# Two cross attentions and their experts: context centred inside the first experts, second values made inside the second attention's first maxima, maxima jobs spread over a tile

## The chip, the cores and the metric

One NeuronCore of a Trainium2 chip runs the whole program; the other seven do nothing. The metric is the time of one execution on the device in microseconds. The kernel before has a median of 3225.78 us over 3 runs (3225.57 to 3232.21). The profile comes from one further execution, with a time of its own. TensorE does the matmuls, VectorE (DVE) the reductions and additions, ScalarE (ACT) the exponentials and copies, GpSimd (POOL) some casts, and SyncE (SP) issues most DMAs.

## The reference, cut to what matters

```python
x = x + tanh(g_xattn[0]) * cross0(layernorm(x), ctx)     # 16 heads of 8, 1024 queries, 6404 keys
x = x + tanh(g_ffn[0])   * moe0(layernorm(x))            # 8 experts, 128 -> 512 -> 128, gelu, biases
x = x + tanh(g_xattn[1]) * cross1(layernorm(x), ctx)     # 8 heads of 64, masked keys, bias on the output
x = x + tanh(g_ffn[1])   * block1(layernorm(x))          # causal self attention, then 8 experts with a capacity

def cross(x, ctx, mask):
    q, k, v = x @ Wq, ctx @ Wk, ctx @ Wv                 # split into heads
    sim  = where(mask, q @ k.T * scale, -max)
    return (softmax(sim) @ v) @ Wo
```

`x` is 1024 tokens by 128, `ctx` 6404 rows by 96, all float32. The kernel takes a row's largest score before it forms the exponentials, and in the second cross attention it works with centred keys: the mean of the valid context rows is subtracted from every row first, which leaves the softmax as it was.

## The kernel before, in words

The program is a row of blocks, and between two blocks all engines meet. In order: the start (first keys and values), attention 0, its projection, a normalization, a gate, the first experts, a normalization, the queries of attention 1, the context block of attention 1, attention 1, its projection, and then the self attention and the second experts.

A score tile holds 128 keys; 6404 keys are 51 tiles. Each attention has eight units (a group of heads and one half of 512 queries) of 51 tiles, 408 tiles in all. For each tile TensorE makes the scores (`score`, L679 in attention 0, L1506 and L1509 in attention 1), ScalarE takes the exponential (L810, L1635), and one tile later TensorE multiplies the result with the values (`weigh`, L691, L1523). In attention 1 VectorE also adds the exponentials up (`add_up`, L1594).

Between these tiles runs a second stream, a written list `JOBS`. It prepares the row maxima of the *next* unit: a job is one or two bf16 matmuls of 493 keys into a PSUM bank (L667, L1489), and one VectorE reduction over them (L776, L1575). Two bank groups take turns, of two banks and of one, so jobs hold two and one maxima in turn, and a job's matmul waits until the reduction of the job two before it is done (`pe.wait_ge(maxed, k - 1)`). In attention 1 the list has three more kinds: `key` (a float32 matmul of 512 keys, L1479; ScalarE rounds it, L1618; VectorE takes the rest, L1572; GpSimd makes the bf16 copy, L1654), `shift` (a transpose of the maxima) and `total` (the sums' reciprocals). Which jobs stand in which tile is fixed by a formula in attention 0 and by the table `until` in attention 1. TensorE and VectorE follow these orders strictly.

- In attention 0 the jobs stand after the score of either pair of heads, none stands behind `weigh`. There are 971 reductions in the job list, over some 354 tiles; the last 54 tiles have none.
- In attention 1 all jobs of a tile stand between its `score` and its `weigh` (on VectorE: before its `add_up`). Before the first tile stands the prelude: the 13 key chunks of the first pair of heads and the 104 maxima of the first unit.

The context block (`context1_block`, L1212 to L1351) stands between the queries and attention 1. It loads the context, transposes it, makes the values of all heads (L1299, two matmuls of 512 columns a tile, 51 tiles), copies them out (L1328) and stores them to DRAM (L1256). Beside that VectorE sums the valid rows (L1338, L1339), takes the mean, subtracts it and masks the result (L1345, L1346), TensorE transposes the centred rows (L1285) and VectorE keeps them (L1350). Attention 1 then loads the values of the first pair of heads back from DRAM (L1647).

The first experts (`experts_block` with the tag `e0`, L1029 on) go expert by expert: up (L1093), gelu (L1121), and one expert later down (L1082) and the weighted sum on VectorE (L1144). Before the first sum the biases are added (L1099 to L1133).

Of the kernel before, what the change touches and what calls it, by code (L numbers as in the profile page):

```python
# [7 lines left out]
F32 = mybir.dt.float32  # L8
# [10 lines left out]
P = 128  # L19
N = 1024  # L20
# [62 lines left out]
class Mem:  # L83


    def __init__(self, nc):
        self.nc, self.stack, self.sems = nc, ExitStack(), []

    def sb(self, name, shape, dt=F32):
        return self.stack.enter_context(self.nc.sbuf_tensor(name, shape, dt))  # L90
# [480 lines left out]
def attention0_block(nc, A, T):  # L571
# [72 lines left out]
    STEPS = 2 * TILES  # L644
    LAST = STEPS - 2 * KT - 6

    with nc.Block() as block:
        @block.tensor
        def _(pe):
# [75 lines left out]
            done = 0  # L725
            while done < LEAD:
                max_job(done)
                done += 1
            for T0 in range(TILES):
# [3 lines left out]
                for b in range(2):  # L733
                    score(T0, b)
                    while done < min(len(JOBS), LEAD + (2 * T0 + b + 1) * (len(JOBS) - LEAD) // LAST):
                        max_job(done)
                        done += 1
                if T0 >= 1:
                    weigh(T0 - 1)
            weigh(TILES - 1)  # L740
# [90 lines left out]
def project_block(nc, tag, A, T, Oraw, wo, out, base, factor):  # L831
# [19 lines left out]
    with nc.Block() as block:  # L851
        @block.sync
        def _(sp):
# [3 lines left out]
            for j in range(GH):  # L857
                sp.dma_start(wox[32 * j:32 * j + HD0, :, :],
                             wo.rearrange("(g j d) n -> j d g n", j=GH, d=HD0)[j]).then_inc(loaded, 16)

        @block.gpsimd
        def _(pool):
            nc.gpsimd.memset(wox[:], 0.0).then_inc(zeroed, 1)

# [164 lines left out]
def experts_block(nc, tag, A, T, xT, comb, w1, b1, w2, b2, F, func, out, base, factor, add):  # L1029

    E = 8
# [6 lines left out]
    tot = m.sb(f"{tag}_tot", [P, NT, D])  # L1038
# [18 lines left out]
    own = m.sem(f"{tag}_vector_chain")  # L1057
    with nc.Block() as block:
        @block.sync
        def _(sp):  # L1060
            if b1 is not None:
                sp.dma_start(b1r[:], b1.rearrange("e (c p) -> (e c) p", p=P)).then_inc(bl, 16)
                sp.dma_start(b2s[:], b2).then_inc(bl, 16)
# [3 lines left out]

        @block.tensor
        def _(pe):
            if b1 is not None:  # L1070
                pe.wait_ge(bl, 32)
                nc.tensor.transpose(bp[:, 0, 0:E * C], b1r[:], T["ident"][0:E * C, 0:E * C]).then_inc(b1t, 1)

            def down(e):
                pe.wait_ge(acted, C * (e + 1))
                for b in range(2):
                    if e >= 1 or b1 is not None:

                        pe.wait_ge(added, 2 * (e - 1) + b + 1 + (2 if b1 is not None else 0))
# [6 lines left out]
            for e in range(E):  # L1086
# [9 lines left out]
                if e == 0 and b1 is not None:  # L1096
# [1038 lines left out]
```

## Time and profile before

| | |
|---|---|
| median of 3 runs | 3225.78 us |
| the profiled execution, its own time | 3228.08 us |
| its span, first to last instruction | 3226.3 us |
| mean granted TensorE clock | 0.885 |
| busy TensorE / VectorE / ScalarE / GpSimd | 81% / 71% / 49% / 2% |
| attention 0, first maxima to last tile | about 96 to 1249 us |
| first experts | about 1305 to 1432 us |
| context block | 1455.6 to 1532 us |
| prelude of attention 1 | 1532 to 1628 us |
| tiles of attention 1 | 1628 to 2717 us |

How to read it: the span is cut into stages by when a line's first and last instruction ran. Within a stage a row of a view gives either one instruction (its start, its length, in brackets how long its engine sat idle before it and who ended that) or a sum over many. Several identical instructions in a row are merged (`x8`). The granted clock is 1.00 at 2.4 GHz and 0.50 at 1.2 GHz; a mean between the two is a mix in time.

### The profile page before, as it was taken

The numbers are of one execution on the slowest core, as the hardware profiler recorded it, in microseconds if no ns is written. First come the engines' busy times: TensorE is split into PE (matmuls) and PEld (weight loads), VectorE is DVE, ScalarE is ACT, GpSimd is POOL, SyncE is SP. The second block draws the span as 40 slices with busy tenths as digits, with TensorE's granted clock in tenths as the row PEclk, the third lists the DMA queues.
The fourth block names the chain that finished last, engine by engine and source line by source line (L and its number), as shares of the span: only waits on it lengthen the run. The fifth ranks groups of instructions, "written<-read, shape, count | busy, mean of one in ns | idle before, by whom it ended". The sixth has DMA issues, their size and how long they took to land. (4 is left out here: it accounts for less than half of the span.)

```text
span 3226.3 us, 39147 instructions
## 1 busy us (share of the span) xinstructions
PE 2618.9 (81%) x15252; PEld 880.7 (27%) x15252; DVE 2302.9 (71%) x3129; ACT 1586.8 (49%) x1698; POOL 77.7 (2%) x118
## 2 busy tenths in 40 slices
PE   5678888888888887787799999899999997279817
PEld 3111111111111112563133333333333333122215
DVE  4988888888888811124788899789888964345373
ACT  3857767777677795224034444344444443223402
POOL 2000000000000000000100000000000000000000
PEclk7589999999999998899589999999999998557758
DMA  7300000000000000105100000000000000100001
GB/s 163 96 1 1 1 1 1 1 1 1 1 1 1 1 1 10 53 6 199 42 1 1 21 25 1 4 21 25 4 21 25 1 7 34 44 22 1 10 0 33
DMA packets 42182, 71.32 MB, mean 22 GB/s; under 512 B 7951, under 2 KB 27898, under 8 KB 40240
## 3 DMA queue, kind: packets, MB, share of 16 engines
q1 hardware_dynamic: 38320, 50.12, 5.0%
q0 software_dynamic: 3104, 17.38, 1.8%
q8 instruction: 123, 2.02, 0.3%
q10 hardware_dynamic: 576, 1.33, 0.2%
q14 instruction: 59, 0.48, 0.1%
HBM read 45.43 MB, written 23.29 MB: 21 GB/s over the span
## 5 line engine op out<-in xcount | busy, mean ns | idle before, releaser
L776 DVE TENSOR_REDUCE cmax<-bank 128x1 f32<-128x493 f32 (+1 forms) x973 | 845.2, 920 | 124.7 <-PE bank L667 123.5
L810 ACT ACTIVATE probs<-bank 128x1024 f32<-128x1024 f32 (+1 forms) x816 | 788.4, 1021 | 295.9 <-PE bank L679 295.0
L1635 ACT ACTIVATE probs<-scores,pen 128x1024 f32<-128x1024 f32 (+1 forms) x408 | 454.4, 1114 | 575.2 <-PE scores L1509 557.2
L1594 DVE TENSOR_TENSOR sums<-sums,probs 128x1024 f32<-128x1024 f32 (+1 forms) x400 | 487.0, 1217 | 49.8 <-ACT probs L1635 46.5
L1575 DVE TENSOR_REDUCE cmax<-maxps 128x1 f32<-128x493 f32 (+1 forms) x682 | 503.6, 776 | 21.3 <-PE maxps L1489 17.7
L667 PE MATMUL bank<-K,Q 50*128 50x493 bf16 x1456 | 366.3, 383 | 147.9 <-DVE cmax L776 147.9
L1523 PE MATMUL acc<-probs,Vs 128*64 128x512 f32 (+1 forms) x1632 | 445.8, 625 | 0.8 <-ACT probs L1635 0.8
L691 PE MATMUL bank<-probs,V 128*9 128x512 f32 (+1 forms) x3264 | 439.6, 611 | 3.6 <-ACT Oraw L789 3.1
L679 PE MATMUL bank<-Q,K 50*128 50x512 bf16 (+1 forms) x1632 | 342.5, 391 | 11.3 <-ACT probs L810 7.8
L1489 PE MATMUL maxps<-k,q 64*128 64x493 bf16 x832 | 183.2, 399 | 41.3 <-DVE cmax L1575 29.8
L1506 PE MATMUL scores<-qH,kH 64*128 64x512 f32 x816 | 207.0, 503 | 2.6 <-DMA shift<-negmT 2.6
L679 PEld LDWEIGHTS bank<-Q,K 50*128 50x128 bf16 (+1 forms) x1632 | 83.3, 94 | 417.3 <-ACT probs L810 365.4
L667 PEld LDWEIGHTS bank<-K,Q 50*128 50x128 bf16 x1456 | 100.8, 95 | 349.1 <-DVE cmax L776 323.3
L1506 PEld LDWEIGHTS scores<-qH,kH 64*128 64x128 f32 x816 | 77.2, 185 | 338.0 <-ACT probs L1635 160.7
L1506 PE MATMUL scores<-qH,kL 64*128 64x512 f32 x816 | 163.9, 397 | 0.0
L1506 PE MATMUL scores<-qL,kH 64*128 64x512 f32 x816 | 163.4, 395 | 0.0
L1509 PE MATMUL scores<-shift,ones 64*128 64x512 bf16 x816 | 161.2, 390 | 0.0
L1955 DVE TENSOR_REDUCE cmax<-maxps 128x1 f32<-128x512 f32 (+2 forms) x192 | 99.4, 554 | 67.0 <-PE maxps L1876 46.4
L1964 ACT ACTIVATE probs<-scores 128x1024 f32<-128x1024 f32 (+3 forms) x96 | 76.0, 810 | 110.0 <-PE scores L1893 87.6
L1523 PEld LDWEIGHTS acc<-probs,Vs 128*64 128x64 f32 (+1 forms) x1632 | 82.0, 135 | 154.7 <-issue 151.0
L889 DVE RECIPROCAL o_inv<-o_sums 128x512 f32<-128x512 f32 x2 | 6.7, 3358 | 155.3 <-PE o_sums L870 155.3
L1144 DVE SCALAR_TENSOR_TENSOR e_acc<-e_yp,comb,e_acc 128x128 f32<-128x128 f32 x120 | 33.8, 344 | 117.1 <-PE e_yp L1082 117.1
(269 smaller groups left out, 2133.3 us busy)
## 6 DMA issues: line engine op xcount, KB each, us to landing
v_dram<-vb SPq DMA_DIRECT2D x12, 1024.0 KB, 4.1
K<-k_parts_dram SPq DMA_DIRECT2D x36, 200.1 KB
Vs<-v_dram POOLq DMA_DIRECT2D x4, 1664.0 KB, 6.7
Vs<-v_dram POOLq DMA_DIRECT2D x4, 1600.0 KB, 6.6
e_w<-in_L_ffn_w SPq DMA_DIRECT2D x16, 256.0 KB, 5.9
ctx_sb<-in_ctx SPq DMA_DIRECT2D x1, 2400.0 KB
ctx_sb<-in_ctx SPq DMA_DIRECT2D x12, 192.0 KB, 3.7
k_parts_dram<-k_parts SPq DMA_DIRECT2D x6, 384.0 KB, 7.4
```

What stands on the lines that cost most here:

```text
L667: ins = nc.tensor.matmul(mp[:, bank_of(k) + n - n0, 0:MW], Q2[r, 2 * g + b, q0:q0 + P], K2[r, 2 * g + b, k0:k0 + MW], start=True, stop=True)
L679: ins = nc.tensor.matmul(sp2[0:kn, n % 2, i, :], K2[r, pr, t * P:t * P + kn], Q2[r, pr, q0:q0 + HALF], start=True, stop=True)
L691: ins = nc.tensor.matmul(acc[32 * j:32 * j + VW, :], V[0:kn, t, 4 * (u // 2) + j, :], probs[0:kn, T0 % 2, j, :], start=(t == 0), stop=(t = ...
L776: nc.vector.tensor_reduce(cmax[:, u % 2, n:n + w], mp[:, bank_of(k):bank_of(k) + w, 0:MW], AX.X, ALU.max).then_inc(maxed, 1)
L810: nc.scalar.activation(probs[0:kn, T0 % 2, 2 * b:2 * b + 2, :], sp2[0:kn, n % 2, :, :], ACT.Exp, scale=scale).then_inc(probs_ready, 1)
L1489: ins = nc.tensor.matmul(mp[:, b + n - n0, 0:MW], q16[r, p, q0:q0 + P], k16[r, k0:k0 + MW], start=True, stop=True)
L1506: nc.tensor.matmul(sp2[:, T0 % 2, i, :], c[r, k], x[r, p, q], start=(n == 0), stop=False)
L1509: ins = nc.tensor.matmul(sp2[:, T0 % 2, i, :], ones1[r, :], shift1[r, u % 2, :], start=False, stop=True)
L1523: ins = nc.tensor.matmul(acc[HD1 * i:HD1 * i + HD1, :], Vs[0:kn, t, HD1 * i:HD1 * i + HD1], probs[0:kn, T0 % PROBS, i, :], start=(t == 0), ...
L1575: nc.vector.tensor_reduce(cmax[:, u % 2, n:n + w], mp[:, b:b + w, 0:MW], AX.X, ALU.max).then_inc(maxed, 1)
L1594: ins = nc.vector.tensor_tensor(sums[0:kn], sums[0:kn], pr, ALU.add)
L1635: nc.scalar.activation(probs[0:kn, T0 % PROBS, :, :], sp2[0:kn, T0 % 2, :, :], ACT.Exp, bias=T["pen"][0:kn, 1, t:t + 1], scale=scale).then ...
```

## The change

The context block is gone. Its parts go to three places.

1. The whole context is loaded in the projection block of attention 0, on SP's queue behind that block's own weights.
2. Summing, mean, subtraction, masking and the transposes of the centred rows stand in the block of the first experts (`experts0_block`): on VectorE the sums ahead of everything, the mean and the subtraction ahead of the first expert's weighted sum, the masking behind it; on TensorE one group of four transposes behind each up-projection from the fourth expert on.
3. Transposes of the plain context, the values and their copies stand in the prelude of attention 1, spread over its jobs (`values_by`). Of the values, ScalarE writes the first pair of heads directly where attention 1 reads them; the other three pairs go to DRAM as before. The context is loaded a second time for this, in chunks.

And in both attentions the jobs are placed otherwise. In attention 0 there are three places in a tile, the third behind `weigh`. In attention 1 half of a tile's jobs (rounded down) stand ahead of `weigh` and `add_up`, the others behind; and a job of two maxima is no longer cut to one to meet a tile's goal.

```diff
 # attention 0
-    STEPS = 2 * TILES
-    LAST = STEPS - 2 * KT - 6
+    LAST = 3 * (TILES - KT) - 9
...
+            def max_jobs(done, step):
+                stop = min(len(JOBS), LEAD + step * (len(JOBS) - LEAD) // LAST)
+                while done < stop:
+                    max_job(done)
+                    done += 1
+                return done
...
                 for b in range(2):
                     score(T0, b)
-                    while done < min(len(JOBS), LEAD + (2 * T0 + b + 1) * (len(JOBS) - LEAD) // LAST):
-                        max_job(done)
-                        done += 1
+                    done = max_jobs(done, 3 * T0 + b + 1)
                 if T0 >= 1:
                     weigh(T0 - 1)
+                done = max_jobs(done, 3 * T0 + 3)
 # projection of attention 0, SP
+            if ctx_sb is not None:
+                sp.wait_ge(zeroed, 2)
+                sp.dma_start(ctx_sb[:, 0:KF, :], A["ctx"][0, 0:KF * P, :].rearrange("(p t) d -> p t d", t=KF)).then_inc(T["ctx_loaded"], 16)
+                sp.dma_start(ctx_sb[0:TAIL, KF, :], A["ctx"][0, KF * P:CTX, :]).then_inc(T["ctx_loaded"], 16)
 # first experts, TensorE
+            def centred_transposes(k):
+                pe.wait_ge(centred, 1)
+                if k >= 2:
+                    pe.wait_ge(ckept, k - 1)
+                for t, n in tiles_of(k):
+                    o = (t - 4 * k) * P
+                    last = nc.tensor.transpose(bp[0:CD, k % 2, o:o + P], cen[:, t, :], T["ident"][:])
+                last.then_inc(ctransposed, 1)
...
+                if centred_chunk(e, c) is not None:
+                    centred_transposes(centred_chunk(e, c))
 # first experts, VectorE
+            dve.wait_ge(T["ctx_loaded"], 32)
+            chain.link(nc.vector.tensor_tensor(cen[:], ctx_sb[:], keys, ALU.mult))
+            nc.vector.tensor_reduce(total[:, CD:CD + 1], mask, AX.X, ALU.add)
+            chain.link(nc.vector.tensor_reduce(total[:, 0:CD], cen[:].rearrange("p t d -> p d t"), AX.X, ALU.add))
...
+            chain.link(nc.vector.tensor_tensor(cen[:], ctx_sb[:], mean[:].unsqueeze(1).broadcast_to([P, KT, CD]), ALU.subtract))
...
+                if e == 0:
+                    nc.vector.tensor_tensor(cen[:], cen[:], keys, ALU.mult).then_inc(centred, 1)
 # attention 1, the list and its places
-    def maxima(u, n, stop):
-        while n < stop:
-            w = min(2 - len(JOBS) % 2, stop - n)
+    def maxima(u, n, stop, end):
+        w = min(2 - len(JOBS) % 2, end - n)
+        while n < stop and n + w <= stop:
...
+    def values_by(k):
+        return min(KT, max(0, k - 1) * KT // (prelude - 8))
...
+    for T0 in range(TILES):
+        start = until[T0 - 1] if T0 else prelude
+        total_here = T0 >= KT and T0 % KT == 1
+        first.append(until[T0] if total_here else start + (until[T0] - start) // 2)
 # attention 1, TensorE, prelude and tiles
             while done < prelude:
                 job(done)
+                for t in range(values_by(done), values_by(done + 1)):
+                    values(t)
                 done += 1
+            pe.wait_ge(vcopied, KT)
...
                 score(T0)
-                while done < until[T0]:
+                while done < first[T0]:
                     job(done)
                     done += 1
                 if T0 >= 1:
                     weigh(T0 - 1)
+                while done < until[T0]:
+                    job(done)
+                    done += 1
 # attention 1, ScalarE, a tile of values
+                act.wait_ge(valued, t + 1)
+                nc.scalar.activation(Vs[0:n, t, :], v[:, 0:P], ACT.Copy)
+                nc.scalar.activation(later[0:n, c % 2, :, t % 4 * P:t % 4 * P + P],
+                                     v[:, P:H1 * HD1].rearrange("p (h d) -> p h d", d=P), ACT.Copy).then_inc(vcopied, 1)
```

The order of TensorE's instructions shows what moves. First attention 0, where `bank<-K,Q` are the maxima of jobs, `bank<-Q,K` the scores and `bank<-probs,V` the `weigh`. Two tiles and a half of the kernel before:

```order
L691 MATMUL bank<-probs,V 9x512 x4
L679 MATMUL bank<-Q,K 128x512 x2
L667 MATMUL bank<-K,Q 128x493 x2
L679 MATMUL bank<-Q,K 128x512 x2
L667 MATMUL bank<-K,Q 128x493 x3
L691 MATMUL bank<-probs,V 9x512 x4
L679 MATMUL bank<-Q,K 128x512 x2
L667 MATMUL bank<-K,Q 128x493
L679 MATMUL bank<-Q,K 128x512 x2
L667 MATMUL bank<-K,Q 128x493 x2
L691 MATMUL bank<-probs,V 9x512 x4
```

The same place in the changed kernel:

```order
L690 MATMUL bank<-probs,V 9x512 x4
L666 MATMUL bank<-K,Q 128x493 x2
L678 MATMUL bank<-Q,K 128x512 x2
L666 MATMUL bank<-K,Q 128x493
L678 MATMUL bank<-Q,K 128x512 x2
L666 MATMUL bank<-K,Q 128x493 x2
L690 MATMUL bank<-probs,V 9x512 x4
L666 MATMUL bank<-K,Q 128x493
L678 MATMUL bank<-Q,K 128x512 x2
L666 MATMUL bank<-K,Q 128x493 x2
```

Two jobs never follow one another directly any more; the third of a tile has moved behind `weigh`.

Second, the prelude of attention 1. Before, TensorE has only keys (`ctxTc,wk`) and maxima (`k,q`) there:

```order
L1479 MATMUL maxps<-ctxTc,wk 128x512
L1489 MATMUL maxps<-k,q 128x493 x8
L1479 MATMUL maxps<-ctxTc,wk 128x512
L1489 MATMUL maxps<-k,q 128x493 x8
L1479 MATMUL maxps<-ctxTc,wk 128x512
```

In the changed kernel the values (`wv,O_stage`) and the transposes of the context (`ident,ctx_rows`) stand between them:

```order
L1508 MATMUL maxps<-ctxTc,wk 128x512
L1518 MATMUL maxps<-k,q 128x493 x2
L1578 MATMUL scores<-wv,O_stage 128x512
L1518 MATMUL maxps<-k,q 128x493
L1578 MATMUL scores<-wv,O_stage 128x512
L1518 MATMUL maxps<-k,q 128x493 x2
L1578 MATMUL scores<-wv,O_stage 128x512
L1518 MATMUL maxps<-k,q 128x493 x3
L1564 MATMUL scores<-ident,ctx_rows 96x128 x4
L1578 MATMUL scores<-wv,O_stage 128x512
L1508 MATMUL maxps<-ctxTc,wk 128x512
```

Between two key chunks there stand now four or five values and one group of four transposes.

Third, a tile of attention 1 that makes keys for the next pair of heads, in the changed kernel (`probs,Vs` is the `weigh`):

```order
L1538 MATMUL scores<-shift,ones 128x512 x2
L1518 MATMUL maxps<-k,q 128x493 x2
L1553 MATMUL scores<-probs,Vs 64x512 x2
L1518 MATMUL maxps<-k,q 128x493
L1508 MATMUL maxps<-ctxTc,wk 128x512
```

Before, the two maxima and the key matmul all stood ahead of that `weigh`.

## Rows read from the trace of the kernel before

**Rows 1.** Windows: start:end us, length, busy (x) per engine, PEclk, DMA share, GB/s.

```profile
330.00:440.00 110.00, 92.62 (x672) 20.40 (x669) 98.50 (x114) 80.00 (x83) 0.00 (x0) 1.00 0.00 1
1335.00:1433.00 98.00, 94.76 (x576) 71.56 (x574) 19.30 (x65) 26.72 (x24) 0.00 (x0) 1.00 0.00 1
1560.00:1600.00 40.00, 28.41 (x59) 5.89 (x57) 29.86 (x34) 3.04 (x6) 3.06 (x5) 0.50 0.00 0
```

**Rows 2.** Windows of line L691 alone: TensorE, weight loads, PEclk, DMA.

```profile
330.00:440.00 110.00, 43.34 (x336) 4.99 (x336) 1.00 0.00 1
```

**Rows 3.** Timeline, TensorE, attention 0: start, length, line, operation [idle before <-releaser].

```profile
606.49 0.38 PE L667 MATMUL bank<-K,Q 50*128 50x493 bf16 x2 [0.86 <-DVE cmax L776]
606.80 1.05 PE L691 MATMUL bank<-probs,V 128*9 128x512 f32 x8
607.78 0.60 PE L679 MATMUL bank<-Q,K 50*128 50x512 bf16 x3
608.01 0.37 PE L667 MATMUL bank<-K,Q 50*128 50x493 bf16 x1
```

**Rows 4.** Page, part 5, group of L776; then the timeline of VectorE.

```profile
L776 DVE TENSOR_REDUCE cmax<-bank 128x1 f32<-128x493 f32 (+1 forms) x973 | 845.2, 920 | 124.7 <-PE bank L667 123.5
...
600.23 1.18 DVE L776 TENSOR_REDUCE cmax<-bank 128x2 f32<-128x986 f32 x1 [0.16 <-PE bank L667]
...
605.24 2.86 DVE L776 TENSOR_REDUCE cmax<-bank 128x2 f32<-128x986 f32 x3 [0.32 <-PE bank L667]
608.42 2.34 DVE L776 TENSOR_REDUCE cmax<-bank 128x1 f32<-128x493 f32 x3 [0.32 <-PE bank L667]
```

**Rows 5.** Timeline, TensorE, attention 0 at the lower clock.

```profile
877.02 1.89 PE L691 MATMUL bank<-probs,V 128*9 128x512 f32 x8
...
881.15 1.89 PE L691 MATMUL bank<-probs,V 128*9 128x512 f32 x8
```

**Rows 6.** Timeline, the context block and its ends.

```profile
1455.57 0.18 POOL L1263 MEMSET ctx_sb<- 128x96 f32 x1 [0.79 <-POOLq L102]
...
1518.46 3.70 PE L1299 MATMUL v_ps<-wv,ctxT 96*128 96x512 f32 x8
1522.00 1.04 PE L1285 MATMUL ctx_cp<-ident,ctx_centred 128*96 128x128 f32 x8
...
1532.18 3.78 PE L1479 MATMUL maxps<-ctxTc,wk 96*128 96x512 f32 x4 [6.01 <-DVE ones_col L1597]
```

**Rows 7.** Timeline, VectorE, first experts and context block.

```profile
1321.01 1.21 DVE L1130 COPY e_combT<-e_bp 8x1024 f32<-8x1024 f32 x1 [16.53 <-PE e_bp L1099]
...
1468.14 5.26 DVE L1338 TENSOR_TENSOR ctx_centred<-ctx_sb,mf 128x4896 f32<-128x4896 f32 x1 [13.31 <-DMA ctx_sb<-in_ctx]
...
1473.44 8.66 DVE L1339 TENSOR_REDUCE ctx_total<-ctx_centred 128x96 f32<-128x4896 f32 x1
```

**Rows 8.** Timeline, TensorE and VectorE, prelude of attention 1 and its end.

```profile
1540.99 2.08 PE L1479 MATMUL maxps<-ctxTc,wk 96*128 96x512 f32 x2
...
1543.81 0.69 DVE L1572 TENSOR_TENSOR kL<-maxps,kH 128x512 fp32r<-128x512 f32 x1 [1.56 <-ACT kH L1618]
1544.41 4.93 DVE L1575 TENSOR_REDUCE cmax<-maxps 128x2 f32<-128x986 f32 x5
...
1548.10 2.08 PE L1479 MATMUL maxps<-ctxTc,wk 96*128 96x512 f32 x2
...
1628.39 0.80 PE L1506 MATMUL scores<-qH,kH 64*128 64x512 f32 x2 [2.65 <-DMA shift<-negmT]
```

**Rows 9.** Timeline, TensorE, tiles of attention 1, the last with a key job.

```profile
2062.64 1.08 PE L1523 MATMUL acc<-probs,Vs 128*64 128x512 f32 x4
...
2064.98 1.08 PE L1523 MATMUL acc<-probs,Vs 128*64 128x512 f32 x4
...
2068.17 1.12 PE L1479 MATMUL maxps<-ctxTc,wk 96*128 96x512 f32 x2 [0.77 <-DVE cmax L1575]
2069.22 1.08 PE L1523 MATMUL acc<-probs,Vs 128*64 128x512 f32 x4
```

More of the change, by code:

```diff
@@ L1057, in experts_block, with centred_chunk @@
     own = m.sem(f"{tag}_vector_chain")
+    cen = m.sb("ctx1_centred", [P, KT, CD])
+    total = m.sb("ctx1_total", [P, CD + 1])
+    mean = m.sb("ctx1_mean", [P, CD])
+    count = m.sb("ctx1_count", [P, 2])
+    ones = m.sb("ctx1_ones", [P, P])
+    onesr = m.sem("c1_ones")
+    totalled = m.sem("c1_totalled")
+    spread = m.sem("c1_spread")
+    centred = m.sem("c1_centred")
+    ctransposed = m.sem("c1_centred_transposed")
+    ckept = m.sem("c1_centred_kept")
+    mask = T["mf"][:, 1, :]
+    keys = mask.unsqueeze(2).broadcast_to([P, KT, CD])
+    FIRST_E = 3
+    def centred_chunk(e, c):
+        n = C * (e - FIRST_E) + c
+        return n if 0 <= n < NC else None
     with nc.Block() as block:
@@ L1104, in _ @@
                     last.then_inc(biased, 1)
+                    pe.wait_ge(totalled, 1)
+                    pe.wait_ge(onesr, 1)
+                    nc.tensor.matmul(bp[:, 0, 0:CD + 1], ones[:], total[:], start=True, stop=True).then_inc(spread, 1)
                 if e >= 1:
@@ L1395, in attention1_block @@
     own = m.sem("a1_vector_chain")
+    ctx_loaded = [m.sem(f"a1_ctx_loaded{i}") for i in range(CTX_RING)]
+    wv_loaded = m.sem("a1_wv_loaded")
+    transposed = m.sem("a1_ctx_transposed")
+    ctxT_ready = m.sem("a1_ctxT_ready")
+    valued = m.sem("a1_valued")
+    vcopied = m.sem("a1_values_copied")
+    v_stored = [m.sem(f"a1_values_stored{i}") for i in range(2)]
     def key_tile(t):
@@ L1526, in weigh, with transposes, values @@
                 ins.then_inc(weighed, 1)
+            def transposes(c):
+                if c >= 2:
+                    pe.wait_ge(ctxT_ready, c - 1)
+                pe.wait_ge(ctx_loaded[c % CTX_RING], 16 * (c // CTX_RING + 1) + (16 if c == NC - 1 else 0))
+                for t, n in tiles_of(c):
+                    o = (t - 4 * c) * P
+                    last = nc.tensor.transpose(bank[0:CD, c % 2, o:o + n], ctx_sb[0:n, c % CTX_RING, t - 4 * c, :], T["ident"][0:n, 0:n])
+                last.then_inc(transposed, 1)
+            def values(t):
+                c, n, o = t // 4, key_tile(t), t % 4 * P
+                if t == 0:
+                    pe.wait_ge(wv_loaded, 16)
+                    transposes(0)
+                if t % 4 == 0:
+                    if c + 1 < NC:
+                        transposes(c + 1)
+                    pe.wait_ge(ctxT_ready, c + 1)
+                if t >= 3:
+                    pe.wait_ge(vcopied, t - 2)
+                nc.tensor.matmul(bank[0:n, 2 + t % 3, :], ctxT[:, c % 2, o:o + n], wv[:], start=True, stop=True).then_inc(valued, 1)
             pe.wait_ge(ones_ready, 1)
@@ L1602, in _ @@
             for T0 in range(TILES):
-                while done < until[T0]:
+                while done < first[T0]:
                     job(done)
@@ L1607, in _ @@
                     add_up(T0 - 1)
+                while done < until[T0]:
+                    job(done)
+                    done += 1
             add_up(TILES - 1)
```

371 lines of the change are left out of this document (191 added, 180 removed).

## The prediction

> **What bounds the kernel now.** I read the page's slices first, then windows by stage, then the timeline of one stretch in each stage, TensorE and VectorE side by side. The median of the runs is 3225.78 us, the profiled execution took 3228.08; the sum below is made against that execution and then lowered by the 2.3 between them.
>
> Attention 0 is bound by neither engine alone. In a quiet stretch TensorE is busy 92.6 of 110 us and VectorE 98.5, at a granted clock of 1.00 [rows 1]; 336 weigh matmuls at 8 a tile are 42 tiles, so a tile takes 2.62 us [rows 2]. TensorE's gap stands ahead of the second job behind the second score (0.86 us, until a reduction ends), VectorE's behind `weigh` (0.32 us, until a maximum arrives) [rows 3, 4]. The reader sees two engines that wait for each other in turn.
>
> The first experts are bound by TensorE, 94.8 of 98 us, with VectorE at 19.3 [rows 1]. The context block lasts from 1455.57 to the first matmul of attention 1 at 1532.18 [rows 6]. The prelude behind it takes 96.2 us to 1628.39 [rows 6, 8]; TensorE is busy 28.4 of 40 us there, at a granted clock of 0.50 [rows 1], so it works at 1.2 GHz and still has gaps, and VectorE waits 1.56 us for each key chunk [rows 8]. In the tiles of attention 1 the two engines are nearly even: ordinary tiles follow each other in 2.34 us, and a tile with a key job takes 4.24, of which TensorE stands 0.77 [rows 9].
>
> **The change part by part.**
>
> *The context block goes.* Its 76.6 us end with a meeting of the engines that attention 1 needs anyway; of this some 0.2 stay between a block's start and its first matmul [rows 6]. Term: -76.4 (bounds -78 and -74).
>
> *The first experts grow.* TensorE has no gap there, so what it gets is paid in full: 51 transposes at 1.04/8 = 0.13 us [rows 6] are 6.6, and the spread of the sums about 0.4 more. On VectorE, idle for 16.53 us before the copy at 1321.01 [rows 7], now stand the product (5.26) and the sum (8.66) [rows 7]: 13.9, with a small sum 14.1, so the copy still comes in time with 2.4 less the start of the block, about 1 us, to spare. Mean, subtraction and masking fall into its idle time, 80% of the stage [rows 1]. The context is loaded behind the projection's weights, two blocks ahead of its use. If the cover were gone (context late, or VectorE later than reckoned), TensorE would stand behind the copy for up to those 14.1 us. Term: +7.0 (bounds +6 and +21, most likely near the low one).
>
> *The prelude takes the values.* Each of its 12 intervals between key chunks gets 4.25 values of two matmuls each; four values take 3.54 us up to the next row [rows 6], 0.88 each, so 3.8, and four transposes, 0.5. TensorE's own work there is 28.4/40 of a 7.11 us interval [rows 1, 8], 5.05 us at 1.2 GHz, about 2.5 at 2.4 GHz. What the clock does decides. At 1.2 GHz TensorE would have 5.05 + 2 x 4.3 = 13.7 us of work per interval and no gap, where it now has gaps; in the context block the same matmuls, without gaps, run at 2.4 GHz. So I take 2.4 GHz, behind the first few microseconds. Then TensorE has 6.8 us an interval and VectorE 4.93 + 0.69 and a wait for the rounded key, which shrinks with the key matmul from 2.08 to about 1 us. The interval comes out between 6.1 (VectorE's 5.6 and half a microsecond) and 7.6 (TensorE with a stall of 0.8); I take 6.9. Twelve are 83 in place of 85; a cold start with values in it adds 4 or so. ScalarE's two copies a tile have 3 pairs of heads to store, and one to keep; they end ahead of the last eight jobs, which no value follows, and hide the last store. Term: +2 (bounds -8 and +16).
>
> *Attention 0, jobs in three places.* By rows: a job's reduction starts 0.41 us behind its issue (608.01 to 608.42), lasts 0.92 on the mean, and a job that waits issues 0.07 behind the end of the reduction it waits for (605.24 + 1.18 to 606.49) [rows 3, 4]; `weigh` starts 0.31 behind that job, and 0.98 later TensorE is free (606.80 to 607.78) [rows 3]. The long tile of before is this loop: 0.41 + 1.18 + 0.07 + 0.31 + 0.98 + 0.23 for the score = 3.18. With a job directly behind `weigh`, which frees the job behind the second score, the loop of a tile with three jobs is 0.41 + 0.92 + 0.07 + 0.31 + 0.98 = 2.69; the score falls out of it. A tile with two jobs is TensorE's work alone, about 1.95 (two scores, two jobs, weigh: 0.46 + 0.52 + 0.98). There are 11 jobs in four tiles (971 over 354): 3 x 2.69 + 1.95 = 10.0 in place of 4 x 2.62 = 10.48. Term: 354/4 x -0.46, rounded with the joins of units left alone: -36. Bounds: 0, if `weigh` and the next issue simply keep the two engines in step as now; -113 if nine tenths of VectorE's 124.7 us of idle time [rows 4] went. The loop is nearer to the first.
>
> *Attention 1, jobs on both sides of weigh.* A key job now follows `weigh`, so the reduction it waits for has had a microsecond more; the 0.77 us of 39 key jobs [rows 9] are 30, of which I take two thirds, since VectorE, which had add_up waiting behind the key, is as full as TensorE. With the joins, -26. Against it: matmuls of one maximum that stood in pairs now stand alone. A lone one costs TensorE 0.23 (607.78 to 608.01 for its like) [rows 3]. Per tile 2.2 maxima were 1.25 such slots and are 1.5 now: 0.05 x 331 tiles = +16. Term: -10 (bounds -41 and +16).
>
> Sum: -76.4 + 7.0 + 2 - 36 - 10 = -113.4, so 3114.7 on the profiled execution's own time and 3112 as a median. Its own range, the terms' bounds taken together but not all at their ends, is 3070 to 3150.
>
> **A rule weighed.** In the steady part of attention 0 TensorE stops in every long tile and the granted clock is still 1.00 [rows 1, 3]; in the prelude it stops about as often and the clock stays at 0.50 [rows 1]. The Trainium skill (TensorE: Matmul & The Clock Gate, A second HAM failure mode: psum-queue depth-cycling) says that a kernel which cycles through PSUM banks can idle in short gaps often enough for the clock to swing between its levels. Attention 0 does not bear that out; by that rule the prelude would be a mixture, which would lie between my term and the first rival.
>
> **The rivals.**
>
> 1. *The prelude stays at 1.2 GHz.* For it: 0.50 over the whole stretch now [rows 1], and new stalls, since the values stand strictly between jobs. Against it: the load more than doubles. Price: 13.7 in place of 7.11 in 12 intervals, +79, in place of my +2. Time 3189. Chance 0.12.
> 2. *The places of the jobs return nothing.* The two engines stay in step at the old period in attention 0, and in attention 1 the lone matmuls cost what the waits give back. For it: VectorE is at 90% [rows 1], and a hand-made loop leaves small delays out. Price: +36 and +10. Time 3158. Chance 0.17.
> 3. *VectorE becomes the bound in attention 0.* Delays are smaller than the loop has them, and the tile falls to 2.75 reductions at 845.2/973 = 0.87, 2.39 us. For it: the reduction's place in PSUM is then always refilled ahead. Against: `weigh` alone is 1.29 with its lead. Price: (2.62 - 2.39) x 354 = 81 in place of 36. Time 3067. Chance 0.12.
> 4. *Slower: attention 0 loses the higher clock.* At the lower level a tile lasts 4.13 us (877.02 to 881.15) [rows 5], against my 2.51 mean: +1.62 a tile. TensorE's one long stop becomes several short ones. From 70 tiles on (113/1.62) the gain is gone; with half of the 354 it would be +287, time 3399. Against it: TensorE's busy share rises, and the lower level follows the joins of units only. This is the swing that the skill's section above describes. Chance 0.03.
>
> The forecast has 0.56. A change of under 0.2% (6.5 us) can't be told from none. Faster by more: all but the fourth, 0.96; within 0.2%: 0.01; slower: 0.03. The range takes in the second and third rival and most of the first: 3060 to 3185.
>
> **What would show it.** The context block's 76 us are absent between the queries and the first key matmul. The experts' TensorE row lengthens by 7 us and stays without gaps; a wait of TensorE for the copy of `e_combT` would show the sums too late. The prelude's windows show a granted clock near 1.00 and intervals of about 6.9 us; 0.50 and over 13 is the first rival. In attention 0 the count of weigh matmuls gives 2.5 us a tile, and VectorE's idle time in front of L776's successor is about 90 us; 2.6 is rival two, 2.4 rival three. In attention 1 TensorE's wait ahead of the key matmuls falls from 0.77 to about 0.2. The forecast is wrong as a whole if a windows row inside the tiles of either attention shows a lower granted clock than before.

## The result and the profile after

The changed kernel takes 3074.47 us (median of 4 runs, 3065.20 to 3077.40) against 3228.99 for the kernel before in the same comparison: a ratio of 0.9509, 95% interval 0.9475 to 0.9544. The forecast was 3112 with a range from 3060 to 3185; the side and the range came true, and the time was 37 us too high. The profiled execution took 3076.0 us, its span is 3073.9, so 152.4 us less than the span before. Split at the first instruction of each stage, in us:

| stage (from, to) | before | after | difference | predicted |
|---|---|---|---|---|
| attention 0 and what is ahead (to the first instruction of the projection block) | 1250.30 | 1186.54 | -63.8 | -36 |
| projection, norm, gate, first experts | 190.67 | 196.27 | +5.6 | +7 |
| queries and context block, to the first key matmul | 91.21 | 15.59 | -75.6 | -76.4 |
| prelude of attention 1, to the first score | 96.21 | 102.17 | +6.0 | +2 |
| tiles of attention 1, to the start of the last `weigh` | 1087.6 | 1061.8 | -25.8 | -10 |
| the rest | 510.3 | 511.5 | +1.2 | 0 |

Each column is one execution. In the traces of the experiments below that leave a stage as in the changed kernel, the second row is 195.5 to 199.0 us and the prelude 100.0 to 102.3, so the last microseconds of +5.6 and +6.0 are within what one kernel varies; the rest behind attention 1, which no edit touches, is 504.6 to 518.8.

The windows of after that answer to [rows 1] (attention 0, experts, prelude):

```profile
330.00:440.00 110.00, 97.82 (x704) 20.71 (x705) 104.09 (x122) 85.16 (x89) 0.00 (x0) 1.00 0.00 1
1268.00:1366.00 98.00, 98.00 (x608) 74.19 (x607) 29.73 (x70) 27.18 (x25) 0.00 (x0) 1.00 0.00 1
1410.00:1480.00 70.00, 68.89 (x215) 23.88 (x214) 50.14 (x57) 38.02 (x100) 6.16 (x10) 1.00 0.39 134
```

Windows of the line of `weigh` alone, each from the start of one `weigh` to the start of another, before (L691) and then after (L690):

```profile
330.88:442.72 111.84, 43.92 (x336) 4.99 (x337) 1.00 0.00 1
331.09:431.34 100.25, 41.83 (x320) 4.74 (x320) 1.00 0.00 1
```

In attention 0 both engines rose, TensorE from 92.62 to 97.82 us and VectorE from 98.50 to 104.09. Before, 336 matmuls (42 tiles) take 111.84 us, 2.66 a tile; after, 320 (40 tiles) take 100.25, 2.51 a tile. The 2.62 of [rows 2] was a little low, since a window with free ends also counts the `weigh` that it cuts. In this window of the prelude TensorE is busy for 98% of the time and the granted clock is 1.00, where it was 0.50.

The timeline of attention 0, TensorE and then VectorE, which answers to [rows 3, 4]:

```profile
341.05 0.38 PE L666 MATMUL bank<-K,Q 50*128 50x493 bf16 x2 [0.65 <-DVE cmax L778]
341.36 1.05 PE L690 MATMUL bank<-probs,V 128*9 128x512 f32 x8
342.34 0.38 PE L666 MATMUL bank<-K,Q 50*128 50x493 bf16 x1
...
339.81 7.15 DVE L778 TENSOR_REDUCE cmax<-bank 128x2 f32<-128x986 f32 x8
347.13 5.29 DVE L778 TENSOR_REDUCE cmax<-bank 128x2 f32<-128x986 f32 x6 [0.17 <-PE bank L666]
```

The group of the reductions on the page (line, engine, operation, tiles, count, busy us, mean ns, idle us before them), as in [rows 4]:

```profile
L778 DVE TENSOR_REDUCE cmax<-bank 128x1 f32<-128x493 f32 (+1 forms) x973 | 844.0, 920 | 63.0 <-PE bank L666 39.1
```

Before, VectorE stopped behind every second or third reduction; now it does eight and six in a row, and its idle time ahead of them fell from 124.7 to 63.0. The maximum behind `weigh` (342.34) is what changed; experiments 1 and 2 test that it is the cause.

The prelude on TensorE, two neighbouring key chunks and what one value costs, then VectorE at such a chunk; these answer to [rows 8]:

```profile
1413.21 1.12 PE L1578 MATMUL scores<-wv,O_stage 96*128 96x512 f32 x2
1414.26 0.38 PE L1518 MATMUL maxps<-k,q 64*128 64x493 bf16 x2
1414.58 1.12 PE L1578 MATMUL scores<-wv,O_stage 96*128 96x512 f32 x2
...
1417.21 1.02 PE L1508 MATMUL maxps<-ctxTc,wk 96*128 96x512 f32 x2
1424.18 1.12 PE L1508 MATMUL maxps<-ctxTc,wk 96*128 96x512 f32 x2
...
1411.95 0.69 DVE L1630 TENSOR_TENSOR kL<-maxps,kH 128x512 fp32r<-128x512 f32 x1 [1.43 <-ACT kH L1679]
```

A tile of attention 1 on TensorE, from one `weigh` to the next, with one maximum behind the first and two ahead of the second:

```profile
1934.94 1.08 PE L1553 MATMUL scores<-probs,Vs 128*64 128x512 f32 x4
1935.95 0.38 PE L1518 MATMUL maxps<-k,q 64*128 64x493 bf16 x1
1935.96 0.60 PE L1535 MATMUL scores<-qH,kH 64*128 64x512 f32 x2
...
1936.99 0.48 PE L1518 MATMUL maxps<-k,q 64*128 64x493 bf16 x2
1937.40 1.08 PE L1553 MATMUL scores<-probs,Vs 128*64 128x512 f32 x4
```

The group of the key matmuls over these tiles, of after:

```profile
L1508 PE MATMUL maxps<-ctxTc,wk 96*128 96x512 f32 (+1 forms) x78 | 45.2, 662 | 5.6 <-DVE cmax L1633 4.3
```

The same group of the kernel before:

```profile
L1479 PE MATMUL maxps<-ctxTc,wk 96*128 96x512 f32 (+1 forms) x78 | 46.1, 674 | 28.6 <-DVE cmax L1575 28.6
```

TensorE's wait for a reduction ahead of the keys, the 0.77 us of [rows 9], went from 28.6 us in all to 4.3. And the lone maximum starts at 1935.95 together with the score at 1935.96: the two run side by side. Experiment 4 prices such a maximum.

### The profile page after: what moved, and what is told of

Read it like the earlier page. It is cut to its first block and busy times, and to the rows that moved or that the text cites. A ratio compares the mean times of both kernels' runs of the same rounds, so it can differ in the third digit from the quotient of the medians.

```text
span 3073.9 us, 38967 instructions
## 1 busy us (share of the span) xinstructions
PE 2586.8 (84%) x15252; PEld 906.6 (29%) x15252; DVE 2293.7 (75%) x3010; ACT 1593.1 (52%) x1749; POOL 73.5 (2%) x115
## 5 line engine op out<-in xcount | busy, mean ns | idle before, releaser
L778 DVE TENSOR_REDUCE cmax<-bank 128x1 f32<-128x493 f32 (+1 forms) x973 | 844.0, 920 | 63.0 <-PE bank L666 39.1
L1633 DVE TENSOR_REDUCE cmax<-maxps 128x2 f32<-128x986 f32 (+1 forms) x563 | 497.9, 907 | 44.7 <-PE maxps L1518 43.2
L666 PE MATMUL bank<-K,Q 50*128 50x493 bf16 x1456 | 385.1, 384 | 87.4 <-DVE cmax L778 76.1
L1553 PE MATMUL scores<-probs,Vs 128*64 128x512 f32 (+1 forms) x1632 | 450.3, 631 | 1.2 <-ACT probs L1723 1.2
L690 PE MATMUL bank<-probs,V 128*9 128x512 f32 (+1 forms) x3264 | 435.1, 605 | 6.6 <-ACT Oraw L791 6.0
L1535 PE MATMUL scores<-qH,kH 64*128 64x512 f32 x816 | 236.4, 541 | 2.7 <-DMA shift<-negmT 2.7
L1518 PE MATMUL maxps<-k,q 64*128 64x493 bf16 x832 | 223.1, 380 | 13.9 <-DVE cmax L1633 11.0
L1535 PE MATMUL scores<-qH,kL 64*128 64x512 f32 x816 | 184.4, 398 | 0.0
L1535 PE MATMUL scores<-qL,kH 64*128 64x512 f32 x816 | 184.0, 397 | 0.0
L1538 PE MATMUL scores<-shift,ones 64*128 64x512 bf16 x816 | 182.4, 393 | 0.0
L1518 PEld LDWEIGHTS maxps<-k,q 64*128 64x128 bf16 x832 | 61.9, 94 | 312.3 <-DVE cmax L1633 177.0
L1553 PEld LDWEIGHTS scores<-probs,Vs 128*64 128x64 f32 (+1 forms) x1632 | 82.4, 136 | 130.8 <-issue 128.2
```

Source lines behind the costliest of these rows:

```text
L666: ins = nc.tensor.matmul(mp[:, bank_of(k) + n - n0, 0:MW], Q2[r, 2 * g + b, q0:q0 + P], K2[r, 2 * g + b, k0:k0 + MW], start=True, stop=True)
L690: ins = nc.tensor.matmul(acc[32 * j:32 * j + VW, :], V[0:kn, t, 4 * (u // 2) + j, :], probs[0:kn, T0 % 2, j, :], start=(t == 0), stop=(t = ...
L778: nc.vector.tensor_reduce(cmax[:, u % 2, n:n + w], mp[:, bank_of(k):bank_of(k) + w, 0:MW], AX.X, ALU.max).then_inc(maxed, 1)
L1518: ins = nc.tensor.matmul(mp[:, b + n - n0, 0:MW], q16[r, p, q0:q0 + P], k16[r, k0:k0 + MW], start=True, stop=True)
L1535: nc.tensor.matmul(sp2[:, T0 % 2, i, :], c[r, k], x[r, p, q], start=(n == 0), stop=False)
L1538: ins = nc.tensor.matmul(sp2[:, T0 % 2, i, :], ones1[r, :], shift1[r, u % 2, :], start=False, stop=True)
```

## The experiments

All runs are one change each against the kernel after, unless said; each ran beside the kernel before, and each has one trace. The stages are read from each run's own trace: attention 0 from the first reduction of its jobs to the projection block (before 1083.3, after 1019.4), the prelude (96.2, 102.2), the tiles of attention 1 from the first score to the start of the last `weigh` (1087.6, 1061.8; expectations written with 1088.0 mean the same stage).

**1. Attention 0's old places.**

```diff
-    LAST = 3 * (TILES - KT) - 9
+    LAST = 2 * (TILES - KT) - 6
-                    done = max_jobs(done, 3 * T0 + b + 1)
+                    done = max_jobs(done, 2 * T0 + b + 1)
-                done = max_jobs(done, 3 * T0 + 3)
```

> The kernel after with one thing undone: attention 0 issues its jobs in two places of a tile again, behind each score, none behind weigh. Theory A, the third place is worth all that attention 0 gained (1250.30 to 1186.54 us up to the projection block, 63.8): about 3138 us (3132 to 3144), the tile of the steady part back at 2.62 us, VectorE's idle time ahead of its reductions back from 63 to about 124 us. Rival, only the steady part's 0.12 us x 354 tiles = 44 us come from the place, the other 20 us come from how the joins of units and the granted clock fell out in that execution: about 3118 us.

Measured: 3132.74 us (3125.01 to 3138.32), ratio to before 0.9705 (0.9668 to 0.9742). Attention 0 takes 1085.6, and the same 42 tiles as above take 111.84 us again. Theory A holds: all that attention 0 gained hangs on the third place, the part at the joins of units too.

**2. The third place ahead of weigh.**

```diff
+                done = max_jobs(done, 3 * T0 + 3)
                 if T0 >= 1:
                     weigh(T0 - 1)
-                done = max_jobs(done, 3 * T0 + 3)
```

> The kernel after with attention 0's third job place moved from behind weigh to ahead of it, so that jobs are cut into the same thirds, but two places follow each other with weigh behind them. Theory A, what counts is that a job stands on either side of weigh (the loop of reduction, issue, maximum and weigh): a tile with three jobs is 2.9 us, one with two jobs 1.95 us, the mean is back at about 2.65, total about 3137 us. Rival, the finer spread of the jobs over tiles is the gain (11 in four tiles in place of the old rule's): about 3080 us.

Measured: 3131.72 us (3126.55 to 3136.98), ratio 0.9709 (0.9676 to 0.9743). The timeline of TensorE in it has the old long stop back:

```profile
400.03 0.38 PE L666 MATMUL bank<-K,Q 50*128 50x493 bf16 x2 [0.86 <-DVE cmax L778]
400.35 1.05 PE L690 MATMUL bank<-probs,V 128*9 128x512 f32 x8
```

Theory A holds: what counts is a job on either side of `weigh`, not the finer cut of the list. Attention 0 takes 1074.6, 11 less than in experiment 1, though the steady tiles are alike: 42 of them take 111.8 us in both. What differs is the clock at the joins of units: summed over windows of 10 us with `weigh` in them, the time short of full clock is 34.7 us in experiment 1 and 23.0 here, 33.5 in before and 23.6 in after. So of after's 64 us some 55 are the steady tiles (0.157 by 354), and the other 9 lie at the joins. The clock's 9.9 is of that size, but that it is the same 9 us is not shown: five traces with after's attention 0 are 18.1 to 28.7 short of full clock and take 1017.9 to 1022.2 us.

**3. Attention 1's old places.**

```diff
-        first.append(until[T0] if total_here else start + (until[T0] - start) // 2)
+        first.append(until[T0])
```

> The kernel after with attention 1's jobs all ahead of weigh and add_up again; how pairs of maxima are cut stays new. Theory A, the place is what took TensorE's wait ahead of key matmuls from 28.6 to 4.3 us and that is the gain of attention 1 (25.8 us): about 3100 us, with the waits ahead of key matmuls back near 0.8 us each. Rival, the gain comes from the cutting of the pairs, or from the values made earlier: about 3075 us.

Measured: 3111.49 us (3106.68 to 3120.47), ratio 0.9646 (0.9609 to 0.9684). The tiles take 1106.4, 45 more than in after and 19 more than in before. The direction is theory A's, the size is not: uncut pairs and the old places together are worse than what stood before. No run separates why.

**4. Attention 1's old cutting.**

```diff
-        w = min(2 - len(JOBS) % 2, end - n)
-        while n < stop and n + w <= stop:
+        while n < stop:
+            w = min(2 - len(JOBS) % 2, stop - n)
```

> The kernel after with one thing undone: pairs of maxima in attention 1 are cut where a tile's share ends, as before; the places on both sides of weigh stay. Measured so far: with the places undone and the cutting new, attention 1's tiles take 1106.4 us, with both new 1061.8, with both old 1088.0. Theory A, with a job allowed on each side of weigh the cutting is worth little: pairs cut at the tile's end give more lone maxima (VectorE 0.66 us for one, 1.18 for two, so 0.15 more for each pair cut) but VectorE is not the bound there; about 3078 us, attention 1's tiles near 1066. Rival, the uncut pairs are what carries the gain together with the places: tiles back near 1088, about 3100 us.

Measured: 3078.11 us (3072.64 to 3083.03), ratio 0.9548 (0.9525 to 0.9570). With experiments 3 and 5 the square is full, in us of attention 1's tiles:

| | old cutting | new cutting |
|---|---|---|
| all jobs ahead of `weigh` | 1087.6 (before), 1088.8 (experiment 5) | 1106.4 |
| jobs on both sides | 1068.1 | 1061.8 |

The place is worth 20 us by itself; the cutting costs 18 with the old place and gives 6 with the new one. Theory A holds.

This run also prices a group of maxima that stands alone. TensorE over the tiles, here and in after:

```profile
1496.38:2564.44 1068.06, 1031.17 (x5733) 403.62 (x5734) 948.22 (x1098) 483.03 (x455) 26.87 (x45) 0.98 0.03 12
1500.57:2562.34 1061.77, 1024.96 (x5733) 402.56 (x5733) 939.15 (x979) 482.98 (x455) 27.00 (x45) 0.98 0.03 12
```

The same 728 maxima stand in 616 groups here and in 497 in after, and TensorE is busy 6.2 us longer: 0.05 us for each group more.

**5. Context and values moved, nothing else.** The edits of 1, 3 and 4 together.

> The kernel after with the context and the second values moved, but the jobs of both attentions placed and cut as before. If the parts add up, it is after plus attention 0's 64 and attention 1's 26 us: about 3164 us, or before minus 65 (the context block's 75.6, less 5.6 in the experts and 6.0 in the prelude). Rival, the parts help each other (for instance the clock at the start of attention 1's tiles): off from 3164 by 10 us or more.

Measured: 3160.05 us (3150.89 to 3168.62), ratio 0.9790 (0.9767 to 0.9813). The parts add up to within 4 us. Moving the context and the values is 0.0210 of the time, 68 us; the places are the other 0.0281, some 90 us, which is what their two stages gave (63.8 and 25.8).

**6. The values in one piece.**

```diff
-        return min(KT, max(0, k - 1) * KT // (prelude - 8))
+        return KT if k else 0
```

> The kernel after with the second values' 51 tiles made in one piece behind the first job of the prelude instead of 4 or so between each two key chunks. Theory A, the values' matmuls are what lifts the granted clock of the prelude, so with them gone from the later chunks it falls back to about 0.50 there: the values take some 49 us by themselves, then the prelude its old 96 us at 0.50, together 45 us more: about 3119 us. Rival, the clock once risen stays near 1.00: the prelude behind the values is bound by VectorE, about 83 us, total about 3105 us.

Measured: 3119.71 us (3117.17 to 3120.76), ratio 0.9664 (0.9632 to 0.9696). The prelude takes 149.7 us, 47.5 more. Two windows of it, with the values and behind them:

```profile
1400.00:1455.00 55.00, 53.76 (x156) 25.01 (x154) 0.52 (x1) 40.40 (x116) 0.56 (x1) 0.95 0.62 214
1460.00:1545.00 85.00, 56.28 (x118) 11.35 (x117) 63.63 (x74) 6.46 (x11) 6.67 (x11) 0.50 0.00 0
```

Theory A holds: 0.95 while the values run, then 0.50 over the other 85 us, in which TensorE is busy 66% of the time (71% in [rows 1]). The values are what holds the clock up, and they must be spread for it.

**7. One maximum a job, three banks in turn, in attention 0.**

```diff
-        return 2 * (k % 2)
+        return k % 3
-    WIDE = (2, 1)
+    WIDE = (1, 1)
-    LEAD = 10
+    LEAD = 15
-                if k >= 2:
-                    pe.wait_ge(maxed, k - 1)
+                if k >= 3:
+                    pe.wait_ge(maxed, k - 2)
```

> The kernel after with attention 0's jobs made of one maximum each, which take three PSUM banks in turn, so that a maximum waits for the reduction three jobs back in place of two. It measures how near VectorE is to the bound. Reductions of one take 0.664 us and of two 1.179: 1456 of one are 967 us against 895 for all of attention 0's maxima at the mix of before. Theory A, the loop with TensorE is loosened but VectorE is the bound: 967 + some 76 us of its other work in the 909 us that its jobs last now, so about 1045 us of jobs, some 100 more: about 3170 us. Rival, TensorE is the bound and VectorE has room: no more than 10 us slower, or faster.

Measured: 3060.77 us (3058.15 to 3063.81), ratio 0.9490 (0.9472 to 0.9509). My theory A was wrong by 109 us, and the rival is right. Its timeline of VectorE:

```profile
339.46 12.83 DVE L778 TENSOR_REDUCE cmax<-bank 128x1 f32<-128x493 f32 x21
```

and its window in the steady part:

```profile
330.00:440.00 110.00, 103.67 (x703) 20.93 (x699) 106.41 (x179) 84.01 (x88) 0.00 (x0) 0.98 0.00 1
```

21 reductions of one maximum take 12.83 us, 0.611 each, though a single record is 0.664 long: reductions in a row overlap. After's eight of two and one take 7.15 us for 12 maxima, 0.596 a maximum. So jobs of one cost VectorE some 3% more, not 8%; and my sum added 76 us of other VectorE work (48 and 28) that stands ahead of attention 0's tiles, not in them. What is left is that the ring takes VectorE's idle time from 63.0 to 23.6 us; attention 0 takes 1011.8, a steady tile 2.49, and VectorE, at 106.41 of 110 us, is now its bound: 4.07 maxima a tile at 0.611 are 2.49.

**8. The third place in the middle of weigh.**

```diff
                 for j in range(GH):
+                    if j == GH // 2:
+                        done = max_jobs(done, step)
                     ins = nc.tensor.matmul(acc[32 * j:32 * j + VW, :], V[0:kn, t, 4 * (u // 2) + j, :],
```

> The kernel after with attention 0's third job place in the middle of weigh, behind two of its four matmuls, instead of behind all four. Theory A, the reduction gets its next maximum half of weigh (0.45 us) earlier, and the last waits of VectorE (63 us) shrink by a third: about 3055 us. Rival, the four matmuls of weigh, which overlap as four column groups, lose their overlap when a job stands between them (0.2 us a tile): about 3130 us.

Measured: 3277.92 us (3266.15 to 3279.31), ratio 1.0167 (1.0149 to 1.0184), slower than before. The rival's direction, at three times its price. TensorE's timeline:

```profile
402.85 1.03 PE L692 MATMUL bank<-probs,V 128*9 128x512 f32 x4
403.81 0.38 PE L666 MATMUL bank<-K,Q 50*128 50x493 bf16 x2
404.13 1.03 PE L692 MATMUL bank<-probs,V 128*9 128x512 f32 x4
```

Half of `weigh` (two matmuls, four records) takes 1.03 us, as long as all four (1.05 for eight records). The four groups of columns run side by side, so a job between them doubles the cost of such a `weigh`, 0.96 us more and not 0.2. The window shows that TensorE has become the bound:

```profile
330.00:440.00 110.00, 108.96 (x569) 20.73 (x569) 85.45 (x97) 68.79 (x72) 0.00 (x0) 0.98 0.00 1
```

It is busy 108.96 of 110 us, where after had 12 us to spare. So a part of the 0.96 went into that idle time: attention 0 takes 1219.5, 200 more, which is 0.57 a tile.

**9. After, and experiment 7, once more.** No edit.

> The kernel after once more, as the measure for the three beside it, and for how much its single executions differ (3065 to 3077 so far). Expected: 3072 us.

> The kernel with attention 0's jobs of one maximum each in three PSUM banks in turn, once more and beside after. It came to 3061 where 3170 was expected. Reading so far: reductions that follow each other overlap, 21 of one maximum take 12.83 us (0.611 each, not 0.664), so that VectorE's work grew by little, and VectorE's idle time ahead of reductions fell from 63 to 24. Expected: attention 0 shorter by 8 us, 3062 us, about 10 below after. Rival: the difference was chance between comparisons, equal within 3 us.

Measured: after 3076.01 us (3070.39 to 3078.39), ratio 0.9525 (0.9495 to 0.9554); the ring 3060.62 (3057.77 to 3070.63), ratio 0.9489 (0.9458 to 0.9519). The ratios' intervals overlap. But the medians are 15.4 apart, the ring's profile shows attention 0 shorter both times (1011.8 and 1009.5, against 1019.4 and 1017.9), and the ten executions of after in both comparisons lie from 3065.20 to 3078.39, the ten of the ring from 3057.77 to 3070.63. Experiments 10 and 11, which have the ring too, show 1011.3 and 1011.0, and experiments 3, 4 and 6, which have after's attention 0, show 1019.8, 1022.2 and 1017.9. I take the ring for faster by some 8 us in attention 0. The other 7 us of the medians are not the ring's: in these two traces the rest behind attention 1 is 518.8 against 507.7 us, a stage that the edit does not touch.

**10. The ring in attention 1 too.**

```diff
 # attention 1, besides the ring in both attentions
-        w = min(2 - len(JOBS) % 2, end - n)
+        w = 1
-        return min(KT, max(0, k - 1) * KT // (prelude - 8))
+        return min(KT, max(0, k - 1) * KT // (prelude - 12))
```

> Jobs of one maximum each, three banks in turn, in attention 1 too. There TensorE is the bound (1022 of 1059 us busy), and it waits 36 us, 15 of them for reductions ahead of maxima and keys. Theory A, those 15 go and lone matmuls overlap with the score on the other half of the rows, so nothing is paid: 3048 us. Rival, each pair split costs TensorE 0.1 us (269 pairs in the tiles, 27 us) or VectorE's extra 269 reductions delay the sums: 3075 us.

Measured: 3066.77 us (3063.39 to 3075.02), ratio 0.9503 (0.9473 to 0.9534), 6 above the ring alone. The tiles of attention 1 take 1073.1, 11 more. TensorE's groups of maxima over these tiles, here, and in the ring alone:

```profile
L1517 PE MATMUL maxps<-k,q 64*128 64x493 bf16 x728 | 261.2, 377 | 8.1 <-DVE cmax L1632 8.0
```

```profile
L1518 PE MATMUL maxps<-k,q 64*128 64x493 bf16 x728 | 198.3, 379 | 11.2 <-DVE cmax L1633 9.4
```

The waits fell a little, the matmuls' busy time rose by a third. Here a maximum alone ahead of `weigh`:

```profile
1933.34 0.37 PE L1517 MATMUL maxps<-k,q 64*128 64x493 bf16 x1
1933.64 1.08 PE L1552 MATMUL scores<-probs,Vs 128*64 128x512 f32 x4
```

It takes 0.30 us up to `weigh`, a pair takes 0.41 (1936.99 to 1937.40 in after). TensorE over all tiles, here and in the ring alone:

```profile
1484.22:2557.35 1073.13, 1043.11 (x5734) 417.12 (x5734) 955.34 (x1210) 482.66 (x455) 26.87 (x45) 0.98 0.03 12
1488.46:2550.44 1061.98, 1024.93 (x5733) 402.39 (x5733) 939.19 (x979) 482.98 (x455) 27.00 (x45) 0.98 0.03 12
```

Its idle time fell from 37.1 to 30.0 us, half of what theory A hoped for, and its busy time rose by 18.2. So it is TensorE's own price and not a delay by VectorE: the rival's first half, at two thirds of its 27 us. Where TensorE is the bound the split costs more than the waits give back.

**11. The shift one tile later, besides the ring in attention 0.**

```diff
                     n = maxima(u + 1, n, goal, NM)
                     if n == NM:
-                        JOBS.append(("shift", u + 1, 0, 0))
+                        shift_due = t + 1
+                elif t == shift_due:
+                    JOBS.append(("shift", u + 1, 0, 0))
...
-        total_here = T0 >= KT and T0 % KT == 1
+        total_here = (T0 >= KT and T0 % KT == 1) or any(j[0] == "shift" for j in JOBS[start:until[T0]])
```

> The kernel with the ring in attention 0, and in attention 1 the job that transposes a unit's negated maxima stands one tile behind its last maximum instead of right behind it. TensorE waited 16.1 us in 7 such places (2.3 each) in the kernel after. Theory A, these waits go: 16 us less than the ring alone, 3046 us. Rival, the row of the next unit then comes late from its DMA and the wait moves to the unit's first score: 3060 us.

Measured: 3047.6 us (3040.97 to 3058.08), ratio 0.9448 (0.9417 to 0.9478), the fastest of all, 13.0 below the ring alone. The edit also puts all jobs of the tile with the shift ahead of `weigh`. The tiles of attention 1 take 1043.8, 18.2 less than with the ring alone (1062.0, the second trace of it). Only 5.5 us of it are the wait itself, 16.1 to 10.6. TensorE at one such place, without the edit:

```profile
1874.13 0.27 PE L1497 MATMUL maxps<-ident,negm 128*8 128x128 f32 x1 [2.68 <-DVE negm L1637]
...
1875.96 1.97 PE L1553 MATMUL scores<-probs,Vs 128*64 128x512 f32 x4
```

and with it:

```profile
1872.76 0.27 PE L1499 MATMUL maxps<-ident,negm 128*8 128x128 f32 x1 [1.74 <-DVE negm L1639]
1872.96 1.08 PE L1555 MATMUL scores<-probs,Vs 128*64 128x512 f32 x4
```

Behind the first stop `weigh` takes 1.97 us, nearly twice its 1.08 at 2.4 GHz, and the window from 1870 to 1880 us has a granted clock of 0.83; behind the second it takes 1.08. All tiles with the edit, to be set beside the last row of experiment 10:

```profile
1489.33:2533.17 1043.84, 1011.26 (x5734) 401.18 (x5734) 938.87 (x979) 483.01 (x455) 27.00 (x45) 0.99 0.03 12
```

TensorE's idle time is 4.5 us less, and its busy time with the same matmuls is 13.7 less. The time short of full clock (whole windows of 10 us, from 1490) is 25.1 us without the edit and 12.0 with it, 13.1 less. So theory A had the sum about right (16 expected) but not where it comes from: about a quarter is the wait, three quarters are the clock behind the stops. The rival is out: no wait for the row's DMA appears at the units' first scores but the first.

## Why the prediction was right, and where it was off

- *The context block*, -76.4: measured -75.6. Right in mechanism and size.
- *The first experts*, +7.0: measured +5.6. The windows of the experts show TensorE without a gap (98.00 of 98), and its wait for the copy of `e_combT` is 1.30 us, where it was 1.31: VectorE's sums fitted, with the microsecond to spare that the step gave them.
- *The prelude*, +2: measured +6.0. The clock rose, as the step said, and experiment 6 shows that the values did it. The failed term is TensorE's 6.8 us an interval: ten intervals from 1410.19 to 1484.08 are 7.39. A value was priced at 0.88 from values in a row; between jobs it takes 1.05 (1413.21 to 1414.26), which is 0.7 on 4.25 of them. In the other traces with this prelude the stage is +3.8 to +6.1.
- *Attention 0*, -36: measured -63.8, the largest miss. The loop by hand gave 2.51 us a tile and the start-to-start window gives 2.51; experiment 2 shows that it is this loop. What failed is, first, the period that it was set against: 2.62, counted in a window that cuts a tile at its ends, where 42 tiles take 2.66 each. So the gain of a steady tile was 0.157 us and not the 0.115 of the step (0.46 over four), 55 us over 354 tiles and not 41, which the step rounded down to 36. Second, the joins of units were "left alone", a term put at nothing without a reason: they gave the other 9 us, and they are gone with the place too (experiment 1).
- *Attention 1*, -10: measured -25.8. The waits were taken at 26 with the joins, and TensorE's idle time over the tiles fell by 23.5 (1087.57 less 1027.24 before, 1061.77 less 1024.96 after). The failed term is the +16 for maxima that stand alone, in both its factors. The groups of maxima rose from 332 to 497 over 331 tiles, from 1.0 a tile and not from 1.25; and the price was attention 0's 0.23, where experiment 4 gives 0.05 a group. With both, TensorE's busy time did not rise at all (1027.24 to 1024.96). It is not the same in every place: a maximum alone ahead of `weigh` takes 0.30 (experiment 10), one behind it starts together with the next score.
- *The signs*: VectorE's idle time ahead of L778 was to be about 90 us and is 63.0, in step with the larger gain. The wait ahead of a key was to be 0.2 us and is 4.3/39 = 0.11. And one sign by which the forecast was to be "wrong as a whole" did come, a window inside attention 1's tiles with a lower clock than before: over these tiles the clock is 19.3 us short of full in before (21.4 in experiment 5) and 25.8 in after (24.3 in its repeat). The time still fell by 25.8 us, so the sign was set too sharply; but the change did pay some 3 to 6 us in clock there, which no term had, and experiment 11 took back 13.
- *The rivals*: the prelude at 1.2 GHz, the places that return nothing and the lost clock in attention 0 are all out by the windows above. The third, VectorE as the bound at 2.39 a tile, did not come with the change (2.51); with experiment 7 it did, at 2.49 a tile, since a maximum costs more alone than in the rival's mix.
- *The swing of the clock* that the Trainium skill describes (TensorE: Matmul & The Clock Gate, A second HAM failure mode: psum-queue depth-cycling) was set aside for the steady part of attention 0, and the traces agree there (1.00 in the window). At the joins of units the clock does fall in both attentions, behind single stops (1.7 to 2.7 us in attention 1) and not in a run of short gaps, and the forecast had no term for it.

## What to carry to other kernels

When two engines hand a buffer back and forth, write the loop out with starts and ends from the timeline (it gave the new period to 1%), and measure the old period from one start to another, not by counting in a window with free ends (2.62 for 2.66 hid a quarter of the gain). Put a piece of the stream on either side of the longest foreign instruction, never inside a group that runs side by side. Then price the joins apart from the steady part: behind the longest stops of TensorE the traces show a stretch at a lower clock, so that shortening them was worth three times the waits saved (18.2 us for 5.5). And take the price of a small matmul from rows with the same neighbours: in attention 1 a further group of maxima cost 0.05 us on the mean and 0.30 ahead of `weigh`, against the 0.23 of the prediction's row.

## What the runs showed that was not expected

- VectorE's reductions in a row overlap: 0.611 us a piece against a record of 0.664. A sum of durations overstates a full engine by 9%.
- Two of the four column groups of `weigh` take 1.03 us, all four 1.05.
- In one prelude (experiment 6) TensorE is 98% busy at a granted clock of 0.95 and then, once the values are through, 66% busy at 0.50.
- Stops of 0.65 us in the steady tiles left the clock at 1.00, and the stop of 2.68 us had a stretch at the lower clock behind it. Between the two the length of a stop does not decide: in the tiles of experiment 11, of nine stops of 1.74 to 1.78 us five have such a stretch behind them and four have none, and a stop of 2.62 us has none. What else decides is open.
